# Two-conv quantised block: codes two pairs ahead, three difference buffers, one extra slot at three borders

### What is the reference?

```python
def qconv(x, w, b, groups, pad):
    xq = fake_quant(x, 8)      # scale = max|x| / 127, taken over the whole tensor
    wq = fake_quant(w, 4)
    return conv(xq, wq, pad, groups) + b

# x: (8, 128, 192, 192) float32
y = qconv(x, w1, b1, groups=128, pad=1)    # depthwise 3x3
y = qconv(y, p1, pb1, groups=1, pad=0)     # pointwise 128x128
y = relu(y)
y = qconv(y, w2, b2, groups=128, pad=1)    # depthwise 3x3
y = qconv(y, p2, pb2, groups=1, pad=0)     # pointwise 128x128
out = relu(y) + x
```

### What does the change do?

Five things are changed. The first load of x is issued ahead of the seven small parameter loads. A ninth slot, `xside`, takes block 8 of pass 2, so that its load is issued right behind the last load of pass 1. In pass 3 `pw_diff` has three buffers in place of two, and ScalarE waits for the reduction three windows back, not two. In pass 4 VectorE makes the codes of the pair two ahead, not one ahead, and does so after both PSUM reads of the pair before. At the border to pass 5 the fourth chunk of integers and the seventh block of x of the first image go to side buffers and are loaded before pass 5 has freed a slot; for that the first image of pass 5 is unrolled on TensorE and VectorE.

```diff
         acc1 = [view(ACC1_AT + k * HW, HW, I16) for k in range(2)]
+        xside = view(ACC1_AT + 2 * HW, XW, F32)
+        def x_slot(n, m):
+            return xside if isinstance(n, int) and n == 0 and m == XS1 else xring[m % XS1]
         yring = [view(k * YW, YW, I16) for k in range(3)]
         yring_f16 = [view(k * YW, YW, F16) for k in range(3)]
-        pw_diff = [view(3 * YW + k * WE, WE, F32) for k in range(2)]
+        pw_diff = [view(3 * YW + k * WE, WE, F32) for k in range(3)]
         half_int = [view(3 * YW + k * HW, HW, I16) for k in range(2)]
...
         xring5 = [view(X5_AT + k * XW, XW, F32) for k in range(XS)]
+        yside, yside_f16 = view(3 * YW, YW, I16), view(3 * YW, YW, F16)
+        xside5 = view(RING2_AT, XW, F32)
+        def y_slot(i, c):
+            return (yside, yside_f16) if isinstance(i, int) and i == 0 and c == 3 else (yring[c % 3], yring_f16[c % 3])
+        def x_slot5(i, q):
+            return xside5 if isinstance(i, int) and i == 0 and q == XS else xring5[q % XS]
         yout = [view(STAGE2_AT + k * XW, XW, F32) for k in range(4)]
...
         HEAD2_EVAC = 2
-        HEAD3_RED = 2
+        HEAD3_RED = 3
         HEAD3_EVAC = 2
...
         def _(sp):
+            def load_x(slot, image, q):
+                return sp.dma_start(slot, image[:, q * XE:(q + 1) * XE])
+            load_x(xring[0], x_mid[0, 0], 0).then_inc(p1_in[0], 16)
             for dst, src in ((dww[:], dw_w), (dwwq[:], dw_q), (dwb[:], dw_b), (dwbq[:], dw_bq),
...
                 sp.dma_start(dst, src).then_inc(params_in, 16)
-            def load_x(slot, image, q):
-                return sp.dma_start(slot, image[:, q * XE:(q + 1) * XE])
-            for m in range(NQ2):
+            for m in range(1, NQ2):
                 if m >= XS1:
...
                 load_x(xring[m % XS1], x_two[n, m // NQ], m % NQ).then_inc(p2_in[m % XS1], 16)
-            for m in range(XS1, NQ2):
+            load_x(xside, x_two[0, XS1 // NQ], XS1 % NQ).then_inc(p2_in[0], 16)
+            for m in range(XS1 + 1, NQ2):
                 load2(0, m)
...
                 sp.dma_start(yring[c % 3].rearrange("p (j n) -> p j n", j=NT), src).then_inc(arrived[c % 3], 16)
-            def load_y2(ints, i, c):
-                sp.dma_start(yring[c % 3], ints[i, :, c].rearrange("c j n -> c (j n)")).then_inc(p5_in[c % 3], 16)
+            def load_y2(ints, i, c, dst=None):
+                dst = yring[c % 3] if dst is None else dst
+                sp.dma_start(dst, ints[i, :, c].rearrange("c j n -> c (j n)")).then_inc(p5_in[c % 3], 16)
             sp.wait_ge(p2_quant_dve, 2 * NPASS1 * NB)
...
                 load_y1(p4_in, i, c)
-            def load_x5(i, q, images=x_ch):
-                sp.dma_start(xring5[q % XS], images[i, :, q * XE:(q + 1) * XE]).then_inc(p5_xin[q % XS], 16)
+            def load_x5(i, q, images=x_ch, dst=None):
+                sp.dma_start(xring5[q % XS] if dst is None else dst, images[i, :, q * XE:(q + 1) * XE]).then_inc(p5_xin[q % XS], 16)
             def chunk4(i, c, last=False):
...
                 sp.wait_ge(p4_stored[k], 64 * (NC // 3))
+            sp.wait_ge(p4_pw, NS + 2)
+            load_y2(ints2, 0, 3, yside)
+            sp.wait_ge(p4_conv, NS)
+            load_x5(0, XS, dst=xside5)
             for c in range(3, NCH):
-                sp.wait_ge(p5_pw, SPC * (c - 2))
-                load_y2(ints2, 0, c)
+                if c > 3:
+                    sp.wait_ge(p5_pw, SPC * (c - 2))
+                    load_y2(ints2, 0, c)
                 for q in (2 * c, 2 * c + 1):
-                    sp.wait_ge(p5_sum, q - 5)
-                    load_x5(0, q)
+                    if q > XS:
+                        sp.wait_ge(p5_sum, q - 5)
+                        load_x5(0, q)
             with sp.Fori(0, NB - 1) as n:
...
                 nc.vector.tensor_scalar(rows1[:, 1 + b * XR:1 + (b + 1) * XR, 0:W],
-                                        xring[m % XS1].rearrange("p (r w) -> p r w", w=W), ainv[:, 0:1], OFFSET,
+                                        x_slot(n, m).rearrange("p (r w) -> p r w", w=W), ainv[:, 0:1], OFFSET,
                                         ALU.mult, ALU.add).then_inc(p2_quant_dve, 1)
...
                 nc.vector.memset(taken[:, w:w + 1], 0.0)
-                nc.vector.tensor_tensor_reduce(out=pw_diff[w % 2],
+                nc.vector.tensor_tensor_reduce(out=pw_diff[w % 3],
                                                in0=psum[:, 4 + 2 * (w % 2):6 + 2 * (w % 2), :].rearrange("p k n -> p (k n)"),
-                                               in1=pw_diff[w % 2], scale=1.0, scalar=-3.0e38, op0=ALU.add, op1=ALU.max,
+                                               in1=pw_diff[w % 3], scale=1.0, scalar=-3.0e38, op0=ALU.add, op1=ALU.max,
                                                accum_out=ymax[:, w:w + 1]).then_inc(p3_reduced, 1)
...
             quant4(0, 0)
+            quant4(0, 1)
             scale_of(2)
...
                 dve.wait_ge(arrived[c % 3], 16 * (NCH // 3) * i + 16 * (c // 3 + 1))
-                nc.vector.tensor_scalar(yring[c % 3], yring[c % 3], requant[:, k:k + 1], rbias,
+                codes, _ = y_slot(i, c)
+                nc.vector.tensor_scalar(codes, codes, requant[:, k:k + 1], rbias,
                                         ALU.mult, ALU.add).then_inc(quanted, 1)
...
                 two_before = (i, u - 2) if u > 1 else (i - 1, NPAIR + u - 2) if not first else None
-                ahead = (i, u + 1) if u + 1 < NPAIR else (i + 1, 0) if not last else None
+                ahead = (i, u + 2) if u + 2 < NPAIR else (i + 1, u + 2 - NPAIR) if not last else None
                 if before:
...
                     lowest4(two_before[1], first and u == 2)
+                if before:
+                    dve_evac4(before[0], 2 * before[1] + 1)
                 if ahead:
...
                 if before:
-                    dve_evac4(before[0], 2 * before[1] + 1)
                     highest4(*before, first and u == 1)
...
                 dve.wait_ge(p5_relu, NSTEP * i + (2 * q + 2 + HEAD5_RELU))
-                nc.vector.tensor_tensor(yout[q % 4], yout[q % 4], xring5[q % XS], ALU.add).then_inc(p5_sum, 1)
+                nc.vector.tensor_tensor(yout[q % 4], yout[q % 4], x_slot5(i, q), ALU.add).then_inc(p5_sum, 1)
             def dve_chunk5(i, c, last=False):
...
             quant_y(0, 0, p5_in, p5_quant, 3, rbias3)
-            with dve.Fori(0, NB - 1) as i:
+            for c in range(NCH):
+                dve_chunk5(0, c)
+            with dve.Fori(1, NB - 1) as i:
                 for c in range(NCH):
...
                 nc.scalar.activation(rows1[:, 1 + b * XR:1 + (b + 1) * XR, 0:W],
-                                     xring[m % XS1].rearrange("p (r w) -> p r w", w=W),
+                                     x_slot(n, m).rearrange("p (r w) -> p r w", w=W),
                                      ACT.Identity, bias=offset_col, scale=ainv[:, 0:1]).then_inc(p2_quant_act, 1)
...
                 act.wait_ge(p3_pw, 2 * n + 1)
-                act.wait_ge(p3_reduced, n + (HEAD3_RED - 1))
-                nc.scalar.activation(pw_diff[w % 2], psum[:, 2 * (w % 2):2 * (w % 2) + 2, :].rearrange("p k n -> p (k n)"),
+                act.wait_ge(p3_reduced, n + (HEAD3_RED - 2))
+                nc.scalar.activation(pw_diff[w % 3], psum[:, 2 * (w % 2):2 * (w % 2) + 2, :].rearrange("p k n -> p (k n)"),
                                      ACT.Relu).then_inc(p3_evac, 1)
...
             pe.wait_ge(p4_evac_rest, NS + HEAD4_EVAC)
-            with pe.Fori(0, NB) as i:
+            def pe_step5(i, k):
+                c, t = divmod(k, SPC)
+                if t == 0:
+                    pe.wait_ge(p5_quant, NCH * i + (c + 1))
+                pe.wait_ge(p5_relu, NSTEP * i + (k + 1))
+                _, codes = y_slot(i, c)
+                pointwise5(codes, t, 4 * (k % 2)).then_inc(p5_pw, 1)
+            for k in range(NSTEP):
+                pe_step5(0, k)
+            with pe.Fori(1, NB) as i:
                 for k in range(NSTEP):
-                    if k % SPC == 0:
-                        pe.wait_ge(p5_quant, NCH * i + (k // SPC + 1))
-                    pe.wait_ge(p5_relu, NSTEP * i + (k + 1))
-                    pointwise5(yring_f16[k // SPC % 3], k % SPC, 4 * (k % 2)).then_inc(p5_pw, 1)
+                    pe_step5(i, k)
 def kernel(x, L0_conv_w1, L0_conv_b1, L0_conv_p1, L0_conv_pb1, L0_conv_w2, L0_conv_b2, L0_conv_p2, L0_conv_pb2):
```

### Where does the old version spend its time?

The page is one execution under the profiler, slowest core; times in us unless marked ns, Lnnn a source line. Parts: engine busy times, 40 slices in busy tenths (PEclk is TensorE's granted clock), DMA queues, the critical chain, the costliest instruction groups (busy, mean ns, idle before and its releaser), DMA issues.

```text
span 2670.8 us, 106583 instructions
## 1 busy us (share of the span) xinstructions
PE 1393.2 (52%) x48296; PEld 805.5 (30%) x48296; DVE 1951.6 (73%) x1565; ACT 1430.6 (54%) x1187; POOL 129.4 (5%) x175
## 2 busy tenths in 40 slices
PE   0000039777777677777888888883223223232222
PEld 0000026555554422224555555551101001011000
DVE  8999969877777889996888888886445445445444
ACT  0000027666665588887999999984333333233332
POOL 0000002111111100000000000000000000000000
PEclk9999999988888899998999999996565655556565
DMA  9999979999999488886999999999999999999999
GB/s 394 426 426 426 426 313 418 427 427 428 403 387 395 192 296 291 290 288 182 259 262 260 263 258 265 258 320 411 430 430 430 429 429 429 429 429 429 430 429 406
DMA packets 147343, 969.55 MB, mean 363 GB/s; under 512 B 12912, under 2 KB 13168, under 8 KB 86896
## 3 DMA queue, kind: packets, MB, share of 16 engines
q1 hardware_dynamic: 126576, 742.71, 74.0%
q10 hardware_dynamic: 20736, 226.50, 20.0%
HBM read 667.17 MB, written 301.99 MB: 363 GB/s over the span
## 4 chain that ended last, share of the span: by engine, by line
DMA 50%; DVE 20%; PE 17%; issue 9%; ACT 3%; SPq 1%; DVEq 0%; ACTq 0%; POOL 0%; POOLq 0%
DMA arena<-x 25%; DMA arena<-ints 24%; PE psum L943 7%; DVE arena L686 6%; DVE arena L731 4%; DVE arena L650 3%; PE psum L953 3%; PE psum L929 3%; ACT arena L816 2%; PE psum L994 2%; DVE col L495 2%; PE psum L989 1%; PE psum L990 1%; DVE arena L546 1%; DVE arena L547 1%
## 5 line engine op out<-in xcount | busy, mean ns | idle before, releaser
L929 PE MATMUL psum<-arena,diag_pair 32*64 32x384 f16 x18432 | 431.4, 341 | 482.5 <-DVE arena L514 367.2
L885 ACT ACTIVATE arena<-psum,col 128x1536 f32<-128x1536 f32 x192 | 301.0, 1628 | 554.7 <-PE psum L960 504.4
L960 PE MATMUL psum<-arena,pw_mat 128*128 128x384 f16 x768 | 241.0, 473 | 613.5 <-DVE arena L662 549.7
L763 ACT ACTIVATE arena<-psum 128x1536 int16<-128x1536 f32 (+1 forms) x384 | 430.0, 1128 | 180.1 <-PE psum L929 127.9
L929 PEld LDWEIGHTS psum<-arena,diag_pair 32*64 32x64 f16 x18432 | 302.1, 110 | 611.7 <-issue 389.3
L662 DVE TENSOR_SCALAR arena<-arena,col 128x6144 int16<-128x6144 int16 x48 | 90.1, 1880 | 430.5 <-DMA arena<-ints 430.5
L943 PE MATMUL psum<-arena,diag 32*32 32x384 f16 x27648 | 366.5, 327 | 30.0 <-ACT arena L763 25.7
L495 DVE TENSOR_REDUCE col<-arena 128x1 f32<-128x3072 f32 x96 | 321.6, 3353 | 29.8 <-DMA arena<-x 29.2
L943 PEld LDWEIGHTS psum<-arena,diag 32*32 32x32 f16 x27648 | 301.1, 88 | 136.9 <-issue 117.6
L731 DVE TENSOR_TENSOR arena<-arena 128x3072 f32<-128x3072 f32 x96 | 318.0, 3352 | 15.4 <-ACT arena L885 15.1
L847 ACT ACTIVATE arena<-psum,col 128x1536 int16<-128x1536 f32 x192 | 313.9, 1635 | 19.1 <-PE psum L953 6.2
(11 more groups left out here) (88 smaller groups left out, 976.4 us busy)
## 6 DMA issues: line engine op xcount, KB each, us to landing
arena<-x SPq DMA_DIRECT2D x280, 1536.0 KB, 37.0
arena<-ints SPq DMA_DIRECT2D x144, 1536.0 KB, 10.6
out<-arena ACTq DMA_DIRECT2D x96, 1536.0 KB, 14.6
ints<-arena ACTq DMA_DIRECT2D x48, 1536.0 KB, 11.8
ints<-arena SPq DMA_DIRECT2D x192, 384.0 KB, 6.2
pww<-pw_w SPq DMA_DIRECT2D x1, 128.0 KB, 2.1
eye_sb<-eyes SPq DMA_DIRECT2D x1, 80.0 KB, 2.1
dwwq<-dw_q SPq DMA_DIRECT2D x1, 45.0 KB, 2.0
```

Source lines behind the costliest of these rows:

```text
L763: nc.scalar.activation(dst, psum[:, bank:bank + banks, 0:TE], ACT.Copy, scale=BITS_ONE).then_inc(evacuated, 1)
L885: nc.scalar.activation(dst, src, ACT.Relu, bias=obias, scale=oscale).then_inc(p5_relu, 1)
L929: last = nc.tensor.matmul(dst.rearrange("p (r w) -> p r w", w=W), diag_pair[i * QUAD:(i + 1) * QUAD, 3 * m + kw, :], four_apart(img1_f16, ...
L960: last = nc.tensor.matmul(psum[:, bank + j, 0:TE], pw_mat[:, 1, :], src, start=True, stop=True)
```

### How fast was the old version?

| | |
|---|---|
| median time (three runs, 2669.07 to 2675.94) | 2672.05 us |
| time of the profiled execution | 2672.62 us |
| its span | 2670.8 us |
| busy share: PE, PEld, DVE, ACT, POOL | 52%, 30%, 73%, 54%, 5% |
| pass 1, with the weights' preparation | 0 to 365 us |
| pass 2 | 366 to 925 us |
| pass 3 | 930 to 1204 us, 32.72 us an image (18 windows) |
| pass 4 | 1207 to 1799 us, 6.02 us a pair (96 pairs) |
| pass 4, starts of five convolutions in a row (L943) | 1400.45, 1403.35, 1406.47, 1409.42, 1412.50 us |
| pass 5 | 1810 to 2671 us |
| DMA share and rate, 975 to 1170 us | 0.83, 288 GB/s |
| DMA share and rate, 1250 to 1750 us | 0.92, 261 GB/s |
| granted TensorE clock in both stretches | 1.00 |

### What was expected?

The time was taken as a sum of passes with different limits, each part costed in its own pass: 3 + 17 + 15 + 1 = 36 us less, so 2636 us, with a range of 2622 to 2656.

### Did it help?

The edit saved 0.65% of the run time.

The changed kernel takes 2654.45 us (2653.32 to 2657.23) against 2672.2 us before: a ratio of 0.9935, 95% interval 0.9917 to 0.9952, so 17.7 us less. The prediction was 2636 us, 36 us less. The profiled execution has a span of 2651.5 us against 2670.8 us, 19.3 us less.

What follows compares the result with a forecast made beforehand.

Steps and rivals of the forecast that it cites:

- the third difference buffer: Pass 3: with another `pw_diff` buffer ScalarE waits for TensorE's difference alone; 18 us over 48 chunks, counted as 17.
- codes two pairs ahead: Pass 4: TensorE no longer waits 0.49 us for codes in every second step; 16 us over 96 pairs, counted as 15.
- With codes ready both should take about 2.92: Pass 4: the step of 3.10 us falls to the other's 2.92, 0.17 us a pair, as moved work fills VectorE's idle 0.59.
- chief doubt: Pass 4, new order: VectorE's PSUM read ends as late as ScalarE's and, if last, gives back part of the 15 us.
- 0.37 us less: Pass 3, each chunk: ScalarE starts when TensorE's difference is ready, 1060.07 us, not at 1060.44 after the reduction frees a buffer.
- The early first load: Pass 1: x's first load leaves near 0.75 us, not 4.03 behind seven parameter issues, so the pass ends earlier; counted as 3 us.
- The ninth slot: Border to pass 2: fills an idle DMA at 360 to 370 us, but the gap only moves; counted as 0.
- The fourth chunk: Border to pass 5: DMA share is already 0.93, so loading it early gives about 1 us.
- The strongest way to a slower kernel: Pass 4: denser matmuls lower the granted clock from 1.00 to 0.84, 69 us over 192 steps, about 2705 us; slower: chance 0.02.

### Why was the prediction wrong?

The direction was right, but the forecast gain of 36 us was twice the measured 17.7. The time lay in the range given, 2622 to 2656 us, by 1.6 us, and that was luck: pass 2, for which nothing was forecast, came out 3.0 us shorter for a cause that stays open. Two terms carried the miss: the third difference buffer was to give 17 us and gave 6.4, and codes two pairs ahead were to give 15 and gave 8.8. In both, the whole of one wait was counted as gain, while another limit stood a few tenths of a microsecond behind it. In pass 3 that was the ring of ScalarE and TensorE through the PSUM banks, 5.20 us a chunk; in pass 4 it was VectorE's order, which keeps two of its reads out of PSUM 3.13 us apart. The gains by pass are read from one trace of each kernel; they add up to 19.3 us, 1.6 more than the medians show.

**Pass 4, "With codes ready both should take about 2.92": this step failed.** TensorE's wait of 0.49 us for codes was real, and it is gone. But the long step of before was VectorE's own chain: its reads out of PSUM stood 3.13 us apart because the minimum and the codes ran between them without a pause. The change moves the codes into the other gap, beside the maximum, and there VectorE again needs 3.13 us from read to read. What was gained is in the other step, which fell from 2.89 to about 2.82: 12.05 us for two pairs became 11.91, which is 7 us over the pass. Most of the rest came at the start of the pass, where the granted clock was low in both (a mean of 0.71 in 1210 to 1230 us before, 0.74 in 1200 to 1220 us after). Two runs show that VectorE's order sets the long step. With the codes still two ahead but in the old place, reads were again 3.12 and 3.13 us apart in every second step and pass 4 took 597.8 us against 596.4, a difference within the 3.1 us by which the same pass 4 varies. With half of the maximum left out, so that VectorE had time, a pair took 5.85 us, where the prediction had 5.84, and pass 4 was 9.7 us shorter. So the missing 0.10 us a pair, 10 us in all, is VectorE's order. The prediction named this as its chief doubt, saying that VectorE's read "now ends as late as ScalarE's", but counted nothing for it: VectorE's idle of 0.59 us stood in the one gap, after the second read, and was counted as if any work could use it. It was used, and the step became as long as the other had been.

The Trainium skill, "TensorE: Matmul & The Clock Gate", section "Architectural detail: the array is 16× 32×32, not 1× 128×128", says that ScalarE's and VectorE's queues are strictly first in, first out. The trace agrees: the convolution had ended at 1299.10 us, ScalarE read it at 1299.13, and VectorE's short read came at 1299.43, behind the maximum.

**Pass 3, "0.37 us less" in each of 48 chunks: the wait was right, its worth was not, and this is the larger miss, 10.6 us.** The wait for a free buffer is gone (16.1 us of it in 960 to 1150 us became 2.8). But a chunk became only 0.19 us shorter, from 5.39 to 5.20 us, and only inside an image: the interval where the loops turn stayed 6.06. That made 0.88 us an image and 6.4 us over the pass. The prediction took the end of TensorE's difference, 1060.07 us, as the moment when ScalarE can start; in the changed kernel ScalarE starts 0.12 us after that end, and the difference itself starts up to 0.15 us after the read that frees its banks, where it was 0.06. The two delays together cost 0.21 us, about the 0.18 that is missing in a chunk. The limit is then a ring: ScalarE reads a window, TensorE refills its banks, ScalarE reads them again and makes codes, 5.20 us in all. Giving 512 of ScalarE's 2048 code columns to VectorE, though VectorE is then busier, brought the chunk to 5.09 us and pass 3 from 258.2 to 255.4 us, so ScalarE's share of the ring was the limit; VectorE became the next, 0.11 us below. Leaving out the subtracting matmuls brought only 0.5 us; in that run the granted clock was 0.92 in the mean, where it had been 1.00, and codes waited 9.5 us for loads. The DMA share, which was to rise from 0.83 to some 0.9, rose to 0.85.

The Trainium skill, "Perfetto Trace Analysis", section "Identifying the Most-Contended Engine", advises to take the engine with the highest occupancy first. Among ScalarE and VectorE that would be ScalarE in pass 4 of both kernels, 413.6 us busy of 450 before and 410.1 after, with VectorE at 404.3 and 404.4. Halving the maximum of the changed kernel shows that work on VectorE was worth 9.7 us there, so here the measurement goes against picking by occupancy alone.

**The border between passes 3 and 4, counted as nothing, cost 0.9 us.** The second early code operation runs ahead of the scale's chain on VectorE: from the last fold to ScalarE's first output it takes 5.1 us in every kernel that has it and 4.2 before.

**The early first load, 3 us: it gave 1.4.** It did leave at 0.75 us, 3.3 earlier, and the kernel with only the changes of passes 3 and 4 has its first codes of pass 2 at 366.4 us, as late as before, where the changed one has them at 365.0. But the DMA rate of the changed kernel in the next microseconds, the last column of its busy times by stretch, is not that of a full stream:

```profile
2.00:4.00 2.00, 0.00 (x0) 0.00 (x0) 0.00 (x0) 0.02 (x1) 0.00 (x0) 1.00 0.73 283
4.00:6.00 2.00, 0.00 (x0) 0.00 (x0) 0.00 (x0) 0.00 (x0) 0.00 (x0) 1.00 0.98 406
```

In the two microseconds after these it is 260 GB/s. Over 0 to 10 us the changed kernel moved 2.73 MB and the one before 2.09 (both by two-microsecond stretches), 0.64 MB more; at the 426 GB/s of pass 1 that is 1.5 us.

**The ninth slot, 0: not refuted, and the 3.0 us of pass 2 stay open.** The gap did move as forecast: after the ninth load DMA share is 0.03 in 378 to 380 us, where it was 1.04. Pass 2 was all the same 3.0 us shorter, most of it in its first 36 us, where TensorE's granted clock was higher (0.89 and 0.94 against 0.84 and 0.73 in 380 to 390 and 390 to 400 us). The slot is hardly the cause: with the changes of passes 3 and 4 alone, without the slot, VectorE's fifth codes of pass 2 stand 32.7 us after its first, against 33.0 in the changed kernel and 35.5 before. Five kernels with the slot and the same pass 2 differ among themselves by 4.2 us, and the one without it lies inside their spread.

**The fourth chunk, 1 us: it gave 0.7 at most.** Pass 5 takes 859.7 us against 860.4, and 859.6 to 862.8 in the other kernels, so no gain is shown. The SyncE queue's waits tell what it did, before and then after; L353 is the wait for a slot:

```profile
SPq L351 <- DMA ints<-arena: 14.4, 1, 14.4
...
SPq L353 <- PE psum L960: 1.6, 1, 1.6
```

```profile
SPq L371 <- DMA ints<-arena: 15.4, 1, 15.4
```

The 1.6 us for a slot are gone, but all stores of pass 4 must have landed before the chunk may be read, and that wait now ends 7.3 us after the first codes of pass 5, where it had ended 6.1 us after them. So the load goes out 7.35 us after these codes (1799.12 against 1791.77 us), where it was 7.70 (1818.09 against 1810.39).

The strongest way to a slower kernel, denser matmuls that lower the granted clock of pass 4 to 0.84, didn't come: TensorE was busy 407 us in 1250 to 1700 us where it had been 394, and the clock is 1.00 there in both kernels.

### What carries over to other kernels?

Before crediting an earlier producer with the wait it ends, list the starts of each engine's short, urgent operation (here a read out of PSUM of 0.55 us) and see which stretch between two of them has no idle time: that engine's order is the limit, and work moved beside another long operation only moves it. Idle time of an engine belongs to one gap in its order and can't be spent in another. When a buffer is added, count only down to the next wait of the same operation, signal delays included, and count separately the intervals where loops turn, which it may not touch at all.

### What did the runs show of the hardware?

With fewer matmuls in pass 3 (441 recorded in 195 us, 129.7 us busy, against 664 and 156.4 us) the granted clock was 0.92 in the mean, where it had been 1.00, and pass 3 came out only 0.5 us shorter, also because codes waited 9.5 us for their loads; this is one execution. And in five kernels with the same pass 2 its length differed by 4.2 us, more than the 1.4 us of the early load or the 0.7 of the fourth chunk, with granted clocks at its start that differ from trace to trace: 0.85 to 1.00 in 390 to 400 us, and 0.73 in the kernel before.
